# Rotating and turning the context inside the attention loop instead of beside the query projection

### Which function is being tuned?

```
x = x + xattn_0(layernorm(x), ctx_512);  x = x + ffn_0(layernorm(x));  ...   (four layers)

q_big   = einsum('bshk,hkq->bshq', (hidden_q @ Wq.T).reshape(b, s, H, K), w_kc_q)
kv_rope = kv_c * cos[None] + rotate_half(kv_c) * sin[None]
q_r     = einsum('bshq,hqr->bhsr', q_big, W_qr)
k_r     = einsum('bld,hdr->bhlr', kv_rope, W_kr)
attn    = softmax(einsum('bhsr,bhlr->bhsl', q_r, k_r), axis=-1)
ctx_c   = einsum('bhsl,bld->bhsd', attn, kv_rope)
out     = einsum('bhsd,hkd->bshk', ctx_c, w_kc_kv).reshape(b, s, H * K) @ Wo.T
```

### Which lines change?

The class `Rotation` now lives through both stages of layer 0. During the projection only the first three batches of the context are loaded and multiplied (two of them added as well), in `project` of the first and last pair. In `attend`, batches 0 and 1 are turned ahead of the loop, and step b of the loop turns batch b + 2: three groups of four transposes go into banks of the scores (`ps_s`), ScalarE writes the high part twice, straight into both halves of `k_all`, and VectorE writes the low part into `k_low`. Values are read from the three `kv` buffers in which the rows were added; keys and values are still stored to HBM for layers 1 and 3, but layer 0 no longer loads them. The folded query weights get a PSUM bank of their own (`ps_a`), and the reciprocal of the totals is taken in place.

The diff, cut to its core:

```diff
class Rotation:
-        self.raw = sb("raw", [KP, 2, NK, DC])
-        self.high = [sb(f"high{i}", [DC, L], F32R) for i in range(2)]
-        self.low = [sb(f"low{i}", [DC, L], F32R) for i in range(2)]
-        self.turn_ps = ps("turn_ps", [P, 2, 512])
+        self.raw, self.turned = sb("raw", [KP, NK, DC]), sb("turned", [KP, NK, DC])
+        self.kv = [sb(f"kv{i}", [KP, NK, DC]) for i in range(self.NB)]
...
+    def multiply_sin(self, pool, b):
...
+        pool.wait_ge(self.ctx_in, 16 * (b + 1))
+        if b:
+            pool.wait_ge(self.rows_done, b)
...
+    def multiply_cos(self, dve, b):
+
+        dve.wait_ge(self.sin_done, b + 1)
+        self.nc.vector.tensor_tensor(self.raw[:], self.raw[:], self.cos[:], ALU.mult).then_inc(self.cos_done, 1)
+
+    def add_rows(self, dve, b):
+
+        dve.wait_ge(self.cos_done, b + 1)
+        if b >= self.NB:
+            dve.wait_ge(self.rows_out[b % self.NB], 16 * (b // self.NB))
+        self.nc.vector.tensor_tensor(self.kv[b % self.NB][:], self.raw[:], self.turned[:], ALU.add).then_inc(self.rows_done, 1)
...
+    def turn(self, pe, b, g, bank):
+
+        if g == 0:
+            pe.wait_ge(self.rows_done, b + 1)
         for t in range(4):
+            last = self.nc.tensor.transpose(bank[0:DC, t * KP:(t + 1) * KP], self.kv[b % self.NB][:, 4 * g + t, :], self.net.ident[0:KP, 0:KP])
+        last.then_inc(self.turn_mm, 1)
+
+    def take_high(self, act, b, g, bank, keys):
...
+        for rows in (slice(0, DC), slice(DC, P)):
+            last = self.nc.scalar.activation(keys[rows, g * MC:(g + 1) * MC], bank[0:DC, 0:MC], ACT.Copy)
+        last.then_inc(self.high_done, 1)
+
+    def take_low(self, dve, b, g, bank, keys, low):
...
+        self.nc.vector.tensor_tensor(low[0:DC, g * MC:(g + 1) * MC], bank[0:DC, 0:MC], keys[0:DC, g * MC:(g + 1) * MC].bitcast(F32),
+                                     ALU.subtract).then_inc(self.low_done, 1)
...
 def project_queries
+        ps_a = None if rope else ps("ps_a", [P, 512])
...
-                pe.wait_ge(c_out if rope else a_out, i + 1)
+                pe.wait_ge(c_out, i + 1)
...
+                pe.wait_ge(a_out, i + 1)
...
-                            last = nc.tensor.matmul(ps_rT[:, (2 * z + a) * DC:(2 * z + a + 1) * DC],
+                            last = nc.tensor.matmul(ps_a[:, (2 * z + a) * DC:(2 * z + a + 1) * DC],
...
-                    rotation.transpose(pe, i, 0)
                     direct(i, par, 0)
-                    rotation.transpose(pe, i, 1)
                     if more:
                         fold_weights(i + 1, 1 - par)
-                    rotation.transpose(pe, i, 2)
                     direct(i, par, 1)
-                    rotation.transpose(pe, i, 3)
                     if more:
                         fold_all(i + 1, 1 - par)
-                    rotation.transpose(pe, i, 4)
-                    rotation.transpose(pe, i, 5)
...
+                    if first:
+                        rotation.multiply_cos(dve, 0)
+                        rotation.add_rows(dve, 0)
...
+                    if first:
+                        rotation.multiply_cos(dve, 1)
+                        rotation.add_rows(dve, 1)
+                    if not more:
+                        rotation.multiply_cos(dve, 2)
...
 def attend
+        TURN_BANK = (0, 2, 3)
+        TURN_AFTER = ((4, 0), (7, 0), (7, 1))
+        TURN_ENDS = {(6, 0): 1, (9, 0): 2, (9, 1): 3}
...
+            if rotation:
+                for b in (0, 1):
+                    load_max(b)
+                    rotation.store_rows(sp, b)
+                for b in (0, 1):
+                    rotation.store_keys(sp, b, k_all[b], k_low[b])
+                for b in range(B):
+                    if b >= 1 and b + 1 < B:
+                        sp.wait_ge(score_mm, 2 * TL * b)
+                        load_max(b + 1)
+                    if b + 2 < B:
+                        if b + 3 < B:
+                            rotation.load(sp, b + 3)
+                        rotation.store_rows(sp, b + 2)
+                        rotation.store_keys(sp, b + 2, k_all[(b + 2) % 3], k_low[(b + 2) % NL])
+                rotation.wait_stores(sp)
+                return
...
+                    if rotation and b + 2 < B and (t, c) in TURN_ENDS:
+                        pe.wait_ge(rotation.low_done, 3 * (b + 2) + TURN_ENDS[t, c])
...
+            def turn(b, g):
+
+                if rotation and b < B:
+                    pe.wait_ge(exp_done, halves(b - 2, *TURN_AFTER[g]))
+                    rotation.turn(pe, b, g, ps_s[:, TURN_BANK[g]])
...
+            if rotation:
+                for g in range(3):
+                    rotation.turn(pe, 0, g, first_bank(0, g))
             for j in range(NM):
                 maxima(0, j)
+            if rotation:
+                pe.wait_ge(max_done, NM - 1)
+                for g in range(3):
+                    rotation.turn(pe, 1, g, first_bank(1, g))
...
                 if b:
                     totals(b - 1)
+                turn(b + 2, 0)
                 values(b, 0)
                 maxima(b + 1, 4)
                 for t in (6, 7, 8):
                     scores(b, t)
                 maxima(b + 1, 5)
+                turn(b + 2, 1)
+                turn(b + 2, 2)
                 values(b, 4)
...
+                    if t == 5:
+                        take_high(b + 2, 0)
+                    if t == 8:
+                        take_high(b + 2, 1)
+                        take_high(b + 2, 2)
...
                 maximum(b + 1, 2)
+                if rotation and b + 2 < B:
+                    if b:
+                        dve.wait_ge(pv_mm, TL * b)
+                    rotation.add_rows(dve, b + 2)
                 maximum(b + 1, 3)
+                take_low(b + 2, 0)
...
                 maximum(b + 1, 5)
+                take_low(b + 2, 1)
+                take_low(b + 2, 2)
                 maximum(b + 1, 6)
+                if rotation and b + 3 < B:
+                    rotation.multiply_cos(dve, b + 3)
...
+                    if t == 5 and rotation and b + 3 < B:
+                        rotation.multiply_sin(pool, b + 3)
```

More of the change, by code:

```diff
@@ L94 @@
     HD = DC // 2
+    NB = 3
     def __init__(self, net, ctx):
@@ L126, in load @@
[L126 to L132, removed]
+        self.raw, self.turned = sb("raw", [KP, NK, DC]), sb("turned", [KP, NK, DC])
+        self.kv = [sb(f"kv{i}", [KP, NK, DC]) for i in range(self.NB)]
+        self.tables_in, self.ctx_in = sem("tables_in"), sem("ctx_in")
@@ L133, in early, with load_tables @@
+        self.sin_done, self.cos_done, self.rows_done = sem("sin_done"), sem("cos_done"), sem("rows_done")
+        self.turn_mm, self.high_done, self.low_done = sem("turn_mm"), sem("high_done"), sem("low_done")
+        self.rows_out, self.high_out, self.low_out = ([sem(f"{n}_out{i}") for i in range(self.NB)] for n in ("rows", "high", "low"))
+    def load_tables(self, sp):
         sp.dma_start(self.cos[:], self.net.inp["kv_cos"].rearrange("(p t) d -> p t d", t=NK)).then_inc(self.tables_in, 16)
@@ L134, in early @@
         sp.dma_start(self.sin[:], self.net.inp["kv_sin"].rearrange("(p t) d -> p t d", t=NK)).then_inc(self.tables_in, 16)
[L135 to L147, removed]
@@ L149, in wait_stores @@
-    def wait_stores(self, sp):
[L150 to L188, removed]
@@ L192, in place @@
[L192 to L202, removed]
-        for t in range(4):
-            last = self.nc.tensor.transpose(self.turn_ps[0:DC, bank, t * KP:(t + 1) * KP], self.rows[:, par, 4 * g + t, :],
-                                            self.net.ident[0:KP, 0:KP])
-        last.then_inc(self.turns_done, 1)
@@ L208, in take_high, with load @@
[L208 to L223, removed]
+    def load(self, sp, b):
+        if b:
+            sp.wait_ge(self.rows_done, b)
+        sp.dma_start(self.raw[:], self.net.inp["ctx_512"][b].rearrange("(p t) d -> p t d", t=NK)).then_inc(self.ctx_in, 16)
@@ new lines, in multiply_sin @@
+    def multiply_sin(self, pool, b):
+        if b == 0:
+            pool.wait_ge(self.tables_in, 32)
+        pool.wait_ge(self.ctx_in, 16 * (b + 1))
+        if b:
+            pool.wait_ge(self.rows_done, b)
+        HD = self.HD
+        self.nc.gpsimd.tensor_tensor(self.turned[:, :, 0:HD], self.raw[:, :, HD:DC], self.sin[:, :, 0:HD], ALU.mult)
+        self.nc.gpsimd.tensor_tensor(self.turned[:, :, HD:DC], self.raw[:, :, 0:HD], self.sin[:, :, HD:DC],
+                                     ALU.mult).then_inc(self.sin_done, 1)
@@ new lines, in multiply_cos, with store_rows @@
+    def multiply_cos(self, dve, b):
[6 more added lines that the diff above has]
+        self.nc.vector.tensor_tensor(self.kv[b % self.NB][:], self.raw[:], self.turned[:], ALU.add).then_inc(self.rows_done, 1)
+    def store_rows(self, sp, b):
+        sp.wait_ge(self.rows_done, b + 1)
+        sp.dma_start(self.net.kv_rows[b], self.kv[b % self.NB][:]).then_inc(self.rows_out[b % self.NB], 16)
```

(154 more changed lines are left out.)

### What does the profiler show before the change?

How to read it: one execution, slowest core, us unless ns; L and a number is a source line. 1 busy time by engine, 2 the same in 40 slices (tenths; PEclk the granted TensorE clock), 3 DMA queues, 4 the chain that set the end, 5 groups by cost and what they waited for, 6 DMA issues and landing times. The chain is left out here.

```text
span 2689.8 us, 35792 instructions
## 1 busy us (share of the span) xinstructions
PE 2397.5 (89%) x12167; PEld 1716.9 (64%) x12167; DVE 1545.2 (57%) x1790; ACT 1052.2 (39%) x2069; POOL 1257.4 (47%) x728
## 2 busy tenths in 40 slices
PE   5757999998599979979999987896799799999878
PEld 3544666665599976646666656655766466666567
DVE  4555676774444446757676744443477577676434
ACT  2433455453245432225445441232322245455335
POOL 1214777774133324547777750000255377777513
PEclk8777999999699989979999997657899799999979
DMA  4664223220244432032323200001320423222023
GB/s 121 196 180 95 67 66 78 55 68 3 67 114 114 116 87 55 27 74 70 76 57 80 62 13 10 31 31 45 91 59 14 90 54 80 66 67 68 1 76 111
DMA packets 147972, 190.70 MB, mean 71 GB/s; under 512 B 70090, under 2 KB 115300, under 8 KB 147844
## 3 DMA queue, kind: packets, MB, share of 16 engines
q1 hardware_dynamic: 147844, 189.03, 27.8%
HBM read 154.64 MB, written 19.66 MB: 65 GB/s over the span
## 5 line engine op out<-in xcount | busy, mean ns | idle before, releaser
L919 DVE TENSOR_REDUCE L_neg_max<-L_ps_max 128x1 fp32r<-128x1500 f32 x327 | 562.7, 1721 | 395.9 <-PE L_ps_max L788 392.7
L975 POOL TENSOR_TENSOR L_total<-L_total,L_prob 125x896 f32<-125x896 f32 x288 | 611.2, 2122 | 41.6 <-ACT net_hT L890 0.4
L890 ACT ACTIVATE L_prob<-L_ps_s 125x448 f32<-125x448 f32 x864 | 399.9, 563 | 344.1 <-PE L_ps_s L816 343.9
L814 PE MATMUL L_ps_s<-L_q,L_k_all 128*125 128x448 f32 x1152 | 426.6, 370 | 0.0
L825 PE MATMUL L_ps_v<-L_prob,L_kv 125*64 125x448 f32 x1728 | 354.3, 545 | 0.0
L788 PE MATMUL L_ps_max<-L_k_all,L_q 128*128 128x500 f32 x981 | 303.8, 419 | 49.8 <-DMA L_k_all<-kv_high 38.1
L788 PEld LDWEIGHTS L_ps_max<-L_k_all,L_q 128*128 128x128 f32 x981 | 179.8, 196 | 173.7 <-issue 95.6
L975 POOL TENSOR_TENSOR L_total<-L_prob 125x896 f32<-125x896 f32 x48 | 109.6, 2282 | 315.8 <-ACT L_prob L890 315.8
L814 PEld LDWEIGHTS L_ps_s<-L_q,L_k_all 128*125 128x125 f32 x1152 | 217.7, 189 | 31.1 <-issue 6.3
L825 PEld LDWEIGHTS L_ps_v<-L_prob,L_kv 125*64 125x64 f32 x1728 | 115.6, 136 | 178.8 <-issue 151.6
L816 PE MATMUL L_ps_s<-net_h_high,net_h_low 65*125 65x448 f32 x576 | 213.4, 370 | 0.0
(11 more groups left out here) (407 smaller groups left out, 4330.4 us busy)
## 6 DMA issues: line engine op xcount, KB each, us to landing
L_k_all<-kv_high SPq DMA_DIRECT2D x96, 375.0 KB, 6.5
L_kv<-kv_rows SPq DMA_DIRECT2D x48, 375.0 KB
L0f_gate<-gates SPq DMA_DIRECT2D x72, 224.0 KB, 3.6
net_h_high<-L_q SPq DMA_DIRECT2D x48, 224.0 KB
net_h_low<-kv_low SPq DMA_DIRECT2D x24, 375.0 KB
L_k_low<-kv_low SPq DMA_DIRECT2D x24, 375.0 KB
L3f_gate<-gates SPq DMA_DIRECT2D x16, 448.0 KB, 3.7
rope_raw<-in_ctx SPq DMA_DIRECT2D x16, 375.0 KB
```

Of the source, the lines that this page charges most:

```text
L814: nc.tensor.matmul(ps_s[0:KP, (n - 1) % 4, 0:CH], k_all[b % 3][:, t * KP:(t + 1) * KP], net.q[:, b, c * CH:(c + 1) * CH], start=True, stop ...
L890: nc.scalar.activation(prob[(TL * b + t) % NP][:, c * CH:(c + 1) * CH], ps_s[0:KP, (halves(b, t, c) - 1) % 4, 0:CH], ACT.Exp).then_inc(exp ...
L919: nc.vector.tensor_reduce(neg_max[b % 2][:, j:j + 1], three, AX.XY, ALU.max, negate=True).then_inc(max_done, 1)
L975: nc.gpsimd.tensor_tensor(total[b % 2][:], prob[TL * b % NP] if t == 1 else total[b % 2][:], prob[(TL * b + t) % NP], ALU.add).then_inc(po ...
```

### What were the times without the change?

| what | value |
|---|---|
| time, median of 3 (lowest to highest) | 2697.2 us (2691.87 to 2700.27) |
| profiled execution, its own time | 2691.61 us |
| its span | 2689.8 us |
| TensorE matmul (PE) busy | 2397.5 us, 89% |
| VectorE (DVE) busy | 1545.2 us, 57% |
| GpSimd (POOL) busy | 1257.4 us, 47% |
| ScalarE (ACT) busy | 1052.2 us, 39% |
| DMA traffic | 190.70 MB |

### What did the forecast say?

The prediction took engine waits to bound the projection and TensorE the attention loop. Projection minus 74, phase change minus 9 and loop plus 39 us gave minus 44 us, near 2653 us, between 2622 and 2686.

### What happened to the run time?

The kernel now needs 2.6% less time.

The changed kernel took 2624.02 us (median of 4, 2620.04 to 2632.64) against 2694.53 us before (4 runs): ratio 0.974, 95% interval 0.9709 to 0.9771, 70.5 us less. The forecast was 2653 us, between 2622 and 2686: the time lies 2 us inside its fast end.

| stretch | before, us | after, us | difference |
|---|---|---|---|
| to the last VectorE instruction of the projection | 195.41 | 115.66 | -79.75 |
| from there to the copy of the first batch's values out of PSUM | 62.30 | 55.37 | -6.93 |
| from there to the same copy of the last batch | 382.92 | 404.74 | +21.82 |
| the rest of the network | 2049.17 | 2045.13 | -4.04 |

The account below looks back on a forecast made before the run.

Parts of the forecast that it names:

- what bounds it is the chain of waits between the engines: Layer 0's query projection: TensorE busy only 87.8 of 120 us at clock 0.73 to 0.76, so waits between engines bound it.
- the turning's own wait for two PSUM banks: Query projection: TensorE idle 37.2 us ahead of the rotation's 192 transposes, mostly for low parts to leave two PSUM banks.
- The projection's size: Query projection without the rotation's transposes and most waits ends near 120 us instead of 194: minus 74 us.
- 75 us of other TensorE work: Projection from 40 to 194 us: 59 of each 120 us is not transposes, scaled to 75 us, plus 5 us remaining waits.
- The phase change: Projection's end to first maxima: 18 us of stores and key reload go, turning batches 0 and 1 costs 9: minus 9 us.
- The attention loop: Layer 0's attention loop, where TensorE is the limit: turning adds 2.8 us to each of 14 batches, plus 39 us.
- priced at 0.19 us each: Attention loop: 12 transposes per batch cost about 2 us of TensorE, by 0.19 us each at the slower clock.
- 0.8 for the maxima and reductions: Attention loop: VectorE's added low parts and context rotations may put another 0.8 us into the lockstep of maxima and reductions.
- the slower way that the prediction named: Attention loop: turning stalls the scores through late score banks, 4 us more per batch in 14 batches, 56 us, about 2709 us.

### Why the direction was right, the reason half wrong, and the gain larger

**The main cause of the gain.** The change takes the rotation's transfers and its engine work out of the query projection, and a pair of heads falls from 20.65 to 9.19 us, which is most of the 79.75 us that the stage lost. The first limit was the transfers: the context loads and rows stores span 125 partitions, and their packets ran five at a time. With these transfers cut in 112 + 13 partitions and nothing else changed, the old kernel fell to 17.16 us a pair and by 1.2% in time. In the window from 40 to 195 us of the kernel before, exactly five of the 3072-byte packets were in flight for 74.1 us. They took 502 us and all others 1090 us of DMA engine time; by an estimate, five engines for the first and an even share of sixteen for the others make 100 + 68 = 168 us per engine in 155 us. That is more than the time there was (from 60 to 120 us more than sixteen packets were in flight for 5.8 us, so their records overlap), but by it these five had no room, while the mean share read 0.59 to 0.69. From 60 to 120 us fewer than five packets of any size were in flight for only 0.2 us. The Trainium skill's "DMA: Bandwidth & Descriptors" (section "Why a DMA increments its semaphore by 16 and not by 1") says that a transfer is spread over the largest number of engines up to 16 that divides the slowest dimension of both its sides, which is 5 for 125, and 16 and 13 for the two parts. The counts of packets in flight agree: from 60 to 120 us exactly five for 31.4 us and never more than seven in the old kernel, and eight to nineteen for 19.7 us with the cut.

**The step that failed: "what bounds it is the chain of waits between the engines".** The prediction read TensorE's 37.2 us of idle time ahead of the transposes, put down to the low parts, as the turning's own wait for two PSUM banks, and gave the transfers no term in its sum. Without any turning (no transposes, no high and low parts, all transfers kept) the old kernel took 20.48 us a pair and 2692.46 us (one run, 2693.07 before): almost nothing was gained. The row one step further back tells why. Timeline of the kernel before, one of these waits:

```profile
118.89 0.96 DVE L188 TENSOR_TENSOR net_cT<-net_cT 125x768 f32<-125x768 f32 x1 [3.22 <-DMA kv_rows<-net_cT]
...
121.17 0.67 DVE L222 TENSOR_TENSOR rope_low<-rope_turn_ps,rope_high 64x500 fp32r<-64x500 f32 x1
...
121.99 1.02 PE L204 MATMUL rope_turn_ps<-net_ident,net_cT 125*64 125x125 f32 x4 [5.16 <-DVE rope_low L222]
```

VectorE stood 3.22 us before the addition until a rows store had landed, and the low part that TensorE waited for came behind that addition in its stream. The engine named by the wait was only the last link. The engines' chain is real, but second: with stores and loads cut to one partition a pair still took 15.32 us. Only the changed kernel, which takes both away, has 9.19 us, with TensorE busy 57.48 of 60 us. That the number came near all the same is luck in part: the change also removes the transfers that the sum had not counted.

**The projection's size.** Forecast -74 us, measured -79.75. Of the difference 1.4 us is the sum's own: it ends the projection at 194 us and starts the phase change at 195.4. Behind 40 us it had 75 us of other TensorE work and 5 us of waits; in the changed kernel TensorE is busy for 68.48 of the 75.66 us from there to the projection's end. The 75 us took the mixed clock of 0.73 to 0.76 over, and the changed stage runs at 1.00: the 128x448 matmuls of the query projection took 457 to 528 ns on average before and 397 to 459 ns after. Windows of the kernel before show what TensorE did as its clock changed (0.50 is the lower of its two levels, 1.2 GHz, and 1.00 the upper, 2.4 GHz):

```profile
107.00:111.00 4.00, 4.00 (x23) 2.90 (x22) 1.53 (x3) 2.27 (x6) 0.30 (x1) 0.77 0.60 169
111.00:115.00 4.00, 4.00 (x27) 3.41 (x26) 1.92 (x4) 2.32 (x5) 1.64 (x2) 1.00 0.62 208
115.00:119.00 4.00, 1.83 (x17) 1.57 (x16) 0.78 (x2) 2.00 (x4) 1.94 (x2) 1.00 0.39 145
119.00:123.00 4.00, 1.01 (x4) 0.54 (x4) 3.69 (x6) 0.00 (x0) 0.00 (x0) 0.51 0.79 219
123.00:127.00 4.00, 2.73 (x15) 2.14 (x15) 3.07 (x4) 1.18 (x2) 0.00 (x0) 0.50 0.95 229
```

The granted clock rose to 1.00 while TensorE was busy for 8 of 8 us; in the next eight it was busy for 2.84, and the clock fell to 0.51. The PSUM bank that the folded query weights got is some 3.3 us of the gain: with the changed kernel put back to the shared bank, the projection ended that much later. Another part may be chance: the second copy of turned output weights, ahead of the steady pairs, started at 41.1 us before and 38.1 after, and at 35.9 to 39.0 us in the other six kernels' traces.

**The phase change.** Forecast -9 us: no stores and no reload of the keys, but two batches turned ahead of the maxima. Measured like for like -9.98: 12.13 us less to the first maxima, 2.15 us more from there to the first scores. This term held.

**The attention loop.** Forecast +39 us for 14 batches, measured +24.87: 21.82 in the 13 that the table shows and 3.05 in the first step; this is the largest miss in the sum. A batch grew by 1.69 us (25.86 to 27.55), not 2.8. The transposes were priced at 0.19 us each, from a stage at a clock of 0.73 to 0.76; the loop runs at 1.00, where doing the 12 transposes twice added 1.28 us, 0.11 each. Timeline of the changed kernel, TensorE, the two places of the turning with the matmul behind each:

```profile
324.53 1.02 PE L157 MATMUL L_ps_s<-net_ident,rope_kv 125*64 125x125 f32 x8
325.48 1.72 PE L783 MATMUL L_ps_v<-L_prob,rope_kv 125*64 125x448 f32 x8
...
344.29 0.62 PE L157 MATMUL L_ps_s<-net_ident,rope_kv 125*64 125x125 f32 x4
344.83 1.72 PE L783 MATMUL L_ps_v<-L_prob,rope_kv 125*64 125x448 f32 x8
```

From start to start these are 0.95 and 0.54 us, 1.49 of the 1.69. That leaves about 0.2 us a batch, which no run took apart, where the prediction had put 0.8 for the maxima and reductions. The turning does not stall the scores (TensorE is busy 40.00 of 40 us in the loop), so the slower way that the prediction named, stalled scores and 2709 us, did not come about: ScalarE's and VectorE's parts fit beside the values' and maxima's matmuls. Both misses go the same way: 5.75 us in the projection and 14.13 us here make the gain larger than forecast.

### What carries over to other kernels?

When a wait names an engine, ask what that engine was waiting for before its last instruction; here two steps back stood a store. Read the DMA share with the shapes: transfers over 125 partitions ran five packets at a time here, and a mean share of 0.69 left no room for them. A stage with two limits gives less for each alone than for both: here a pair went from 20.65 us to 20.48 without the turning, to 17.16 with the wide transfers, and to 9.19 without both.

### What did the runs show of the hardware that was not expected?

In the loop VectorE's multiplication by the cosines took 2.50 us (median) against 0.96 us at the projection's end, same shape. Timeline of the changed kernel, VectorE:

```profile
329.61 1.72 DVE L906 TENSOR_REDUCE L_neg_max<-L_ps_max 128x1 fp32r<-128x1500 f32 x1 [1.39 <-PE L_ps_max L742]
331.25 2.52 DVE L128 TENSOR_TENSOR rope_raw<-rope_raw,rope_cos 125x768 f32<-125x768 f32 x1
```

GpSimd is adding probabilities at that moment, two additions in a row, the first of them until 332.95 us:

```profile
330.82 4.89 POOL L981 TENSOR_TENSOR L_total<-L_total,L_prob 125x896 f32<-125x896 f32 x2
```

The multiplication ended 0.82 us after that first addition. With the loop's transposes done twice it started later against the addition, which there ran until 342.27 us:

```profile
340.15 4.89 POOL L981 TENSOR_TENSOR L_total<-L_total,L_prob 125x896 f32<-125x896 f32 x2
341.78 1.31 DVE L128 TENSOR_TENSOR rope_raw<-rope_raw,rope_cos 125x768 f32<-125x768 f32 x1
```

It took 1.31 us and ended 0.82 us behind the addition again; in both kernels all 13 multiplications of the loop end 0.81 to 0.82 us behind one. Where VectorE starts first, GpSimd pays. Timeline of the changed kernel, the addition of the rows:

```profile
341.98 0.95 DVE L135 TENSOR_TENSOR rope_kv<-rope_raw,rope_turned 125x768 f32<-125x768 f32 x1
342.05 5.06 POOL L981 TENSOR_TENSOR L_total<-L_total,net_hT 125x896 f32<-125x896 f32 x2
```

VectorE's 0.95 us are as at the projection, and the first of these two GpSimd additions takes 2.83 us where the one at 330.82 took 2.13. The Trainium skill's "SBUF — State Buffer" (section "SBUF: two separate sides") describes a port pair that VectorE, in an instruction with two SBUF inputs, and GpSimd lock for a whole instruction, so that the second waits. These rows agree in kind.
